# Two buffers for the loads of a middle attention, and an experts stage pipelined over groups, in a chain of sixteen stages

## The chip, the cores and the metric

The kernel runs on one core of one Trainium2 chip. The metric is the time of one execution on the device in microseconds (us), the median over several runs. One execution is also profiled; its span and its own time stand in the table below.

## What is computed

Four blocks follow each other on 32 sequences of 100 tokens with 128 channels (`x`), with a context of 1444 tokens per sequence (`ctx`) and one condition vector per sequence (`cond`). Blocks 0, 1 and 3 are attention blocks that the change does not edit. Block 2 is the one that matters here:

```python
nx = layer_norm(x, gamma, beta)
q, k, v = nx @ Wq, ctx @ Wk, ctx @ Wv
weights = softmax(q @ k.T * 128 ** -0.5)        # 100 x 1444, one head
evidence = weights @ v
combined = concatenate([nx, evidence, cond broadcast over the tokens])   # 3 x 128
probs = softmax(combined @ router_W + router_b)                # 3 experts
h = silu(combined @ e_w1[e] + e_b1[e])                         # 384 -> 256, per expert
routed = sum over e of probs[e] * (h @ e_w2[e] + e_b2[e])      # 256 -> 128
gate = sigmoid(silu(combined @ gate_w1 + gate_b1) @ gate_w2 + gate_b2)
x = x + gate * (routed @ out_w + out_b)
```

All of it is in float32.

## The kernel before, in words

`build` writes sixteen stages one after the other. A `Stage` has its own semaphores, its own SBUF tiles and the whole PSUM (`ps`, 8 banks of 512 columns); between stages all engines meet at a barrier. Within a stage each engine has a program of its own, and the order of the work is what these programs say, with waits on semaphores between them (`OPEN` is the count that a semaphore has at the start, and `at(n)` is `OPEN + n`). Nothing is reordered by a planner. `Chain` is a row of dependent instructions on one engine, each of which is waited for before the next.

The change edits two stages of block 2. The stage before them, `pre2`, has left `q` already multiplied by the key weights in `QT`, and `nx` in `KT`.

**`attend2`, the middle attention (lines 1333 to 1480)** works on one sequence (a batch `b`) at a time, 32 in all. Per batch SP loads the context twice: as channels (`ctx_channels`, 128 x 1444, line 1363, 722 KB) for the scores, and as tokens (`ctx_tokens`, 12 chunks of 121 tokens, line 1369 with 11 full chunks, 665.5 KB, and line 1371 with the last 113 rows, 56.5 KB) for the values. TensorE makes the scores in three spans (line 1387), turns the probabilities chunk by chunk (line 1394) and multiplies them with the tokens (line 1403). Its order is `scores(b + 1)`, then `values(b)` with the turns ahead of the products. DVE takes the maxima (line 1456), normalises (line 1468) and copies the result to `AT` (line 1472). ACT makes the exponentials (line 1427), copies the next `q` (line 1419) and evicts the turned probabilities (line 1436).

Each of the two context tiles has one buffer. So `load_channels(b)` waits until the scores of batch `b - 1` are done, and `load_tokens(b)` until the value products of `b - 1` are done. SP issues both kinds, in turn, on one queue:

```python
load_channels(0)
for b in range(NB - 1):
    load_channels(b + 1)
    load_tokens(b)
load_tokens(NB - 1)
```

**`experts` (lines 1482 to 1630)** works on a group of four sequences (400 tokens, `GT`), 8 groups in all. Its weights are loaded once ahead of the groups. Per group: TensorE multiplies the attended context with the value weights (line 1583); DVE puts `nx`, the evidence and the condition vector, repeated over 100 tokens, into `combined` (lines 1529 to 1533); TensorE makes the router's logits (line 1587) and then seven hidden tiles of 128 x 400 (line 1577, helper `over_inputs`): two for each of three experts and one for the gate, each as three products over the three parts of `combined`, in turn into PSUM banks 2 and 3. Meanwhile DVE and ACT make the softmax of the logits (lines 1537 to 1546, Exp in line 1622), and ACT makes Silu of each hidden tile with the bias of its column (line 1625). TensorE then multiplies the hidden tiles with the second layer, per sequence into one of banks 4 to 7 (lines 1605, 1607); DVE evicts them with the biases (lines 1552, 1553) and mixes the three experts by their probabilities (lines 1556, 1558, a chain of 12 instructions); TensorE turns the mixed rows into bank 2 (line 1610), ACT copies them out (line 1630), TensorE makes the output product into bank 3 (line 1614), and DVE adds the bias, multiplies by the gate (its Tanh in line 1628) and adds to `X` (lines 1563 to 1569). A float32 product counts as two MATMUL instructions in the profile.

Every group begins with a wait of TensorE on the last addition of the group before it (line 1582), so groups do not overlap.

Of the kernel before, what the change touches and what calls it, by code (L numbers as in the profile page):

```python
# [79 lines left out]
def build(nc, x, ctx_t, ctx_n, cond_t, weights, cols, rows, const, out, NB, last=99, probe=None):  # L80
    NG = NB // GB
    with ExitStack() as top:
# [1250 lines left out]
        def attend2():  # L1333
# [3 lines left out]
            with Stage("attend2") as st:  # L1337
                ps = st.ps
                q = st.sb("q", [P, TOK])
                xt = st.sb("ctx_channels", [P, CTX])  # L1340
                xn = st.sb("ctx_tokens", [KC, CHUNKS, P])
# [14 lines left out]
                with st.block() as block:  # L1356
                    @block.sync
                    def _(sp):
                        def load_channels(b):

                            sp.wait_ge(score_ps, at(b * 3))
                            sp.sem_inc(passed, 1)
                            sp.dma_start(xt[:, :], ctx_t[b]).then_inc(xt_in, 16)

                        def load_tokens(b):

                            sp.wait_ge(o_ps, at(b))
                            sp.sem_inc(passed, 1)
                            sp.dma_start(xn[:, 0:CHUNKS - 1, :],
                                         ctx_n[b, 0:(CHUNKS - 1) * KC, :].rearrange("(c p) d -> p c d", p=KC)).then_inc(xn_in, 16)  # L1370
                            sp.dma_start(xn[0:KLAST, CHUNKS - 1, :], ctx_n[b, (CHUNKS - 1) * KC:CTX, :]).then_inc(xn_in, 16)

                        load_channels(0)
                        for b in range(NB - 1):
                            load_channels(b + 1)
                            load_tokens(b)
                        load_tokens(NB - 1)

                    @block.tensor
                    def _(pe):  # L1380
                        def scores(b):
# [4 lines left out]
                            for t, (k0, n) in enumerate(spans):  # L1386
                                pe.matmul(ps[0:TOK, t, 0:n], q[:, :], xt[:, k0:k0 + n], start=True, stop=True).then_inc(score_ps, 1)

                        def values(b):
# [9 lines left out]
                            for c in range(CHUNKS):  # L1399
# [3 lines left out]
                                mm = pe.matmul(ps[:, 6, 0:TOK], xn[0:rows_of[c], c, :], probT[0:rows_of[c], c, :],  # L1403
# [78 lines left out]
        def experts():  # L1482
# [5 lines left out]
            with Stage("experts") as st:  # L1488
# [4 lines left out]
                hid = st.sb("hidden", [P, 7, GT])  # L1493
                probs = st.sb("probs", [TOK, GB, 3])
# [11 lines left out]
                w_in = st.sem("w_in")  # L1506
                ev_ps, comb_ready = st.sem("ev_ps"), st.sem("comb_ready")
# [10 lines left out]
                with st.block() as block:  # L1518
# [6 lines left out]
                    def _(dve):  # L1525
                        dve.wait_ge(w_in, OPEN + 32)
                        for g in range(NG):
# [4 lines left out]
                            dve.wait_ge(ev_ps, OPEN + g + 1)  # L1532
                            dve.tensor_copy(comb[:, 1, :], ps[:, 0, 0:GT]).then_inc(comb_ready, 1)
# [13 lines left out]
                                                   lrec[:, :].rearrange("p (k o) -> p k o", o=1).to_broadcast([TOK, GB, 3]), ALU.mult))  # L1547
                            for k in range(GB):
# [11 lines left out]

                            olink = Chain(dve, out_chain, g, 4)
# [8 lines left out]

                    @block.tensor
                    def _(pe):
                        pe.wait_ge(w_in, OPEN + 32)

                        def over_inputs(o, w0, width, dst_cols=None):
                            for i in range(3):
                                mm = pe.matmul(o, W[:, w0 + i * width:w0 + i * width + P], comb[:, i, :], start=(i == 0), stop=(i == 2))
                            return mm

                        for g in range(NG):  # L1580

                            pe.wait_ge(out_chain, OPEN + g * 4)
                            pe.matmul(ps[:, 0, 0:GT], W[:, n["wv"]:n["wv"] + P], AT[:, 0, bass.ds(g * GT, GT)], start=True, stop=True).then_inc(ev_ps, 1)
                            pe.wait_ge(comb_ready, OPEN + (g + 1) * 3)
                            for k in range(GB):
# [3 lines left out]
                            mm.then_inc(logit_ps, 1)  # L1589
                            for j in range(7):  # L1590
# [245 lines left out]
```

## Time and profile before

| | |
|---|---|
| time, median of 3 runs | 5694.65 us (5692.41 to 5703.82) |
| time of the profiled execution | 5695.68 us |
| its span | 5693.9 us |
| busy share PE, PEld, DVE, ACT, POOL | 80%, 47%, 69%, 52%, 34% |
| middle attention (`attend2`), first load to last copy | 3560.2 to 4039.9 |
| experts, first product to last addition | 4051.3 to 4377.7 |

PE is TensorE's matmul, PEld its weight loads, DVE VectorE, ACT ScalarE, POOL GpSimd; SPq is the queue of SyncE, which issues the DMAs. Busy shares are over the whole span, of which the three cross attentions of blocks 0, 1 and 3 take the most; what the two edited stages do is read from their own stretches. PEclk is the clock that TensorE was granted, as a share of 2.4 GHz; 0.50 is 1.2 GHz.

### The profile page before, as it was taken

Reading aid. Unit: us, or ns where it says so; the run is one execution under the profiler, and the core shown is the slowest. Engines: PE = TensorE matmul, PEld = TensorE weight load, DVE = VectorE, ACT = ScalarE, POOL = GpSimd, SP = SyncE. Lnnn points to the kernel's source line nnn. Section 1 sums busy time; section 2 is a strip of 40 time slices with the busy share of each in tenths; the row PEclk is TensorE's granted clock in tenths of the full one; section 3 lists DMA queues with packets and bytes.
Section 4 is the critical chain, followed back from the end, with each engine's and each line's share of the span. In section 5 each row is a group of like instructions: output and inputs, shape, how many; then the busy total and the mean of one; then the engine's idle time right before and its main releaser. Section 6 shows DMA issues by size and latency. Waiting matters only on the chain. (4 is left out here: it accounts for less than half of the span.)

```text
span 5693.9 us, 161443 instructions
## 1 busy us (share of the span) xinstructions
PE 4541.6 (80%) x65296; PEld 2675.4 (47%) x65296; DVE 3913.7 (69%) x7511; ACT 2966.0 (52%) x6431; POOL 1913.8 (34%) x2292
## 2 busy tenths in 40 slices
PE   4666999999974665999999976666687599999997
PEld 2333555555532433555555533455454355555553
DVE  2667888888743766888888854222223688888885
ACT  1223777777731222777777752222112277777775
POOL 2103333433202105555555500000000555555550
PEclk6557999999985566999999987777777699999999
DMA  1213444444300203444444410333100344444441
GB/s 31 43 22 77 102 112 97 104 112 96 67 7 18 42 15 83 96 96 96 96 96 96 90 24 1 104 104 98 43 0 1 83 96 96 95 95 94 96 95 32
DMA packets 417657, 406.29 MB, mean 71 GB/s; under 512 B 164532, under 2 KB 334388, under 8 KB 416664
## 3 DMA queue, kind: packets, MB, share of 16 engines
q1 hardware_dynamic: 416920, 395.97, 31.2%
q8 instruction: 523, 8.57, 0.7%
q14 instruction: 214, 1.75, 0.1%
HBM read 131.28 MB, written 2.25 MB: 23 GB/s over the span
## 5 line engine op out<-in xcount | busy, mean ns | idle before, releaser
L1264 DVE TRANSPOSE_TENSOR_REDUCE cross_block_max<-cross_psum 128x25 f32<-128x800 f32 x2304 | 2268.1, 1005 | 396.9 <-PE cross_psum L1072 356.9
L1204 ACT ACTIVATE cross_prob<-cross_psum 128x400 f32<-128x400 f32 x4608 | 2064.6, 501 | 457.0 <-PE cross_psum L1116 284.6
L1128 PE MATMUL cross_psum<-cross_prob,cross_v_and_ones 128*32 128x200 f32 x18432 | 1277.5, 348 | 77.5 <-DVEq L556 68.2
L1072 PE MATMUL cross_psum<-cross_q_packed,cross_k_packed 64*128 64x100 bf16 x18432 | 828.3, 209 | 131.2 <-DVE cross_block_max L1264 116.8
L1072 PEld LDWEIGHTS cross_psum<-cross_q_packed,cross_k_packed 64*128 64x128 bf16 x18432 | 479.6, 95 | 924.6 <-DVE cross_block_max L1264 479.7
L1116 PE MATMUL cross_psum<-cross_q_packed,cross_k_packed 64*128 64x100 bf16 x18432 | 820.1, 206 | 51.4 <-ACT cross_prob L1204 33.8
L1116 PEld LDWEIGHTS cross_psum<-cross_q_packed,cross_k_packed 64*128 64x128 bf16 x18432 | 545.3, 94 | 167.1 <-ACT cross_prob L1204 79.7
L1018 POOL CAST cross_k_part<-cross_k_rest 128x512 bf16<-128x512 f32 x288 | 176.2, 612 | 1256.0 <-ACT cross_k_rest L1177 1256.0
L1128 PEld LDWEIGHTS cross_psum<-cross_prob,cross_v_and_ones 128*32 128x32 f32 x18432 | 366.8, 108 | 279.7 <-DVEq L556 77.6
L1095 PE MATMUL cross_psum<-cross_ctx_channels,cross_w 128*128 128x512 f32 x576 | 342.5, 679 | 37.2 <-DMA cross_ctx_channels<-in_ctx_t 25.4
L1020 POOL TENSOR_TENSOR cross_k_rest<-cross_k_rest,cross_k_part 128x512 f32<-128x512 f32 x288 | 333.5, 1158 | 53.1 <-POOL cross_k_part L1021 35.5
L1023 POOL TENSOR_TENSOR cross_k_part<-cross_k_rest,cross_k_part 128x512 bf16<-128x512 f32 x288 | 333.4, 1158 | 52.1 <-POOL cross_k_part L1023 34.8
L748 ACT ACTIVATE self_prob<-self_psum 100x800 f32<-100x800 f32 x128 | 105.4, 836 | 459.2 <-PE self_psum L719 459.2
L1103 PE MATMUL cross_psum<-cross_w,cross_ctx_channels 128*128 128x128 f32 x2304 | 340.5, 293 | 0.0
L1103 PEld LDWEIGHTS cross_psum<-cross_w,cross_ctx_channels 128*128 128x128 f32 x2304 | 286.9, 196 | 89.2 <-issue 87.7
L1177 ACT ACTIVATE cross_k_rest<-cross_psum,bias_columns 128x512 f32<-128x512 f32 x288 | 197.9, 687 | 249.1 <-PE cross_psum L1095 249.1
L249 POOL MEMSET pre_ln_minus_half<- 100x4 f32 x4 | 0.4, 101 | 889.4 <-POOLq L130 889.4
L1403 PE MATMUL attend_psum<-attend_prob_turned,attend_ctx_tokens 121*128 121x100 f32 (+1 forms) x768 | 168.6, 416 | 149.9 <-DMA attend_ctx_tokens<-in_ctx_n 149.9
L1181 ACT ACTIVATE cross_v_and_ones<-cross_psum 128x512 f32<-128x512 f32 (+1 forms) x288 | 163.7, 568 | 227.7 <-PE cross_psum L1103 227.7
L699 PE MATMUL self_psum<-self_k_packed,self_q_packed 128*100 128x100 bf16 x1024 | 119.2, 294 | 147.3 <-DMA self_k_packed<-self_k_part 80.9
L1403 PEld LDWEIGHTS attend_psum<-attend_prob_turned,attend_ctx_tokens 121*128 121x128 f32 (+1 forms) x768 | 160.7, 321 | 155.4 <-DMA attend_ctx_tokens<-in_ctx_n 155.4
L1472 DVE COPY attn_channels<-attend_psum 128x100 f32<-128x100 f32 x32 | 8.4, 262 | 323.9 <-PE attend_psum L1403 323.9
(207 smaller groups left out, 5556.6 us busy)
## 6 DMA issues: line engine op xcount, KB each, us to landing
cross_k_packed<-cross_k_part SPq DMA_DIRECT2D x576, 384.0 KB
cross_ctx_tokens<-in_ctx_n SPq DMA_DIRECT2D x64, 704.0 KB, 4.6
attend_ctx_channels<-in_ctx_t SPq DMA_DIRECT2D x32, 722.0 KB, 7.5
cross_ctx_channels<-in_ctx_t SPq DMA_DIRECT2D x32, 704.0 KB, 5.3
attend_ctx_tokens<-in_ctx_n SPq DMA_DIRECT2D x32, 665.5 KB
cross_q_packed<-cross_q_part SPq DMA_DIRECT2D x576, 25.0 KB
self_q_packed<-self_q_part SPq DMA_DIRECT2D x192, 50.0 KB
self_k_packed<-self_k_part SPq DMA_DIRECT2D x192, 50.0 KB
```

The lines of the kernel that those rows point to most:

```text
L1018: klink(pool.tensor_copy(kp[0][:, k], krest[:, k]))
L1020: klink(pool.tensor_tensor(krest[:, k], krest[:, k], kp[0][:, k], ALU.subtract))
L1023: klink(pool.tensor_tensor(kp[2][:, k], krest[:, k], kp[1][:, k], ALU.subtract))
L1072: mm = pe.matmul(flat[:, o:o + TOK], kx[rn][rows, pr, k0:k0 + P], qx[rn][rows, pr, :], start=True, stop=True, tile_position=(a * SLOT, 0))
L1095: pe.matmul(ps[:, bank_of("K", u, t, r), :], W[:, 0:P], xt[:, t * TBLK:(t + 1) * TBLK], start=True, stop=True).then_inc(k_ps, 1)
L1103: mm = pe.matmul(ps[:, bank, c * P:(c + 1) * P], xt[:, k0:k0 + P], W[:, P:2 * P], start=True, stop=True)
L1116: mm = pe.matmul(ps[:, bank_of("S", u, a, r), i // 2 * TOK:(i // 2 + 1) * TOK], kx[rs][rows, pr, k0:k0 + P], qx[rs][rows, pr, :], start=Tr ...
L1128: mm = pe.matmul(ps[32 * j:32 * j + 32, SUM, half_ * 2 * TOK:(half_ + 1) * 2 * TOK], v[rv][:, c0:c0 + 32], prob[:, k % PROBS, :, j * TOK:( ...
L1177: act.activation(krest[:, t * TBLK:(t + 1) * TBLK], ps[:, bank_of("K", u, t, r), :], ACT.Identity, bias=col(bk)).then_inc(k_ready, 1)
L1204: act.activation(prob[:, k % PROBS, a, :], ps[:, bank_of("S", u, a, r), 0:GT], ACT.Exp, scale=ISQ).then_inc(prob_ready, 1)
L1264: dve.tensor_reduce(bmax[:, u, :], flat[:, base:base + 2 * GT].rearrange("p (k i) -> p k i", i=32), AX.X, ALU.max, apply_transpose=True).t ...
L1403: mm = pe.matmul(ps[:, 6, 0:TOK], xn[0:rows_of[c], c, :], probT[0:rows_of[c], c, :], start=(c == 0), stop=(c == CHUNKS - 1))
```

## The change

In `attend2` both context tiles get a second buffer (`xt[b % 2]`, `xn[b % 2]`). A load of channels for batch `b` now waits for the scores of batch `b - 2` in the place of `b - 1`, a load of tokens for the value products of `b - 2`; in addition each waits until the load before it of the same kind has landed. SP's order at the start is channels 0, channels 1, tokens 0.

In `experts` the part of the first layer that belongs to the condition vector is computed once for all 32 sequences ahead of the groups (seven small products into bank 1, with the biases added by DVE into `cond_bias`). The hidden tiles are then products over two parts of `combined`, and Silu takes its bias per sequence from `cond_bias`, so each hidden tile takes four calls of 128 x 100. The router still uses the three parts. The programs of TensorE, DVE and ACT are reordered: value, router and hidden of group `g + 1` stand ahead of the output of group `g`. Banks 2 and 3 are still shared by the hidden tiles and the output, so the turns of group `g` wait for all Silu calls of group `g + 1`.

The diff, cut to its core:

```diff
@@ attend2
-                xt = st.sb("ctx_channels", [P, CTX])
-                xn = st.sb("ctx_tokens", [KC, CHUNKS, P])
+                xt = [st.sb(f"ctx_channels{s}", [P, CTX]) for s in range(2)]
+                xn = [st.sb(f"ctx_tokens{s}", [KC, CHUNKS, P]) for s in range(2)]
...
                         def load_channels(b):
-                            sp.wait_ge(score_ps, at(b * 3))
+                            sp.wait_ge(score_ps, at((b - 1) * 3))
+                            sp.wait_ge(xt_in, at(b * 16))
...
                         def load_tokens(b):
-                            sp.wait_ge(o_ps, at(b))
+                            sp.wait_ge(o_ps, at(b - 1))
+                            sp.wait_ge(xn_in, at(b * 32))
...
                         load_channels(0)
-                        for b in range(NB - 1):
-                            load_channels(b + 1)
+                        load_channels(1)
+                        load_tokens(0)
+                        for b in range(1, NB):
+                            if b + 1 < NB:
+                                load_channels(b + 1)
                             load_tokens(b)
-                        load_tokens(NB - 1)
@@ experts, DVE
+                        dve.wait_ge(cond_ps, OPEN + 1)
+                        for j in range(7):
+                            dve.tensor_scalar(cbias[:, j, :], ps[:, 1, j * NB:(j + 1) * NB], col("eb1", j) if j < 6 else col("gb1"),
+                                              None, ALU.add).then_inc(cond_ready, 1)
...
+                        combined(0)
+                        link = router(0)
+                        for g in range(NG):
+                            if g + 1 < NG:
+                                combined(g + 1)
+                            mixed(g, link)
+                            if g + 1 < NG:
+                                link = router(g + 1)
+                            output(g)
@@ experts, TensorE
-                            pe.wait_ge(out_chain, OPEN + g * 4)
...
+                        for j in range(7):
+                            w0, width = w1_of(j)
+                            mm = pe.matmul(ps[:, 1, j * NB:(j + 1) * NB], W[:, w0 + 2 * width:w0 + 2 * width + P], COND[:, :], start=True, stop=True)
+                        mm.then_inc(cond_ps, 1)
...
+                                for i in range(2):
+                                    mm = pe.matmul(ps[:, 2 + j % 2, 0:GT], W[:, w0 + i * width:w0 + i * width + P], comb[:, i, :], start=(i == 0), stop=(i == 1))
...
+                        def output(g):
+                            pe.wait_ge(hid_ready, OPEN + min(g + 2, NG) * 7)
...
+                        value(0)
+                        router(0)
+                        hidden(0)
+                        for g in range(NG):
+                            if g + 1 < NG:
+                                value(g + 1)
+                            experts_out(g)
+                            if g + 1 < NG:
+                                router(g + 1)
+                                hidden(g + 1)
+                            output(g)
@@ experts, ACT
-                                act.activation(hid[:, j, :], ps[:, 2 + j % 2, 0:GT], ACT.Silu,
-                                               bias=col("eb1", j) if j < 6 else col("gb1")).then_inc(hid_ready, 1)
+                                for k in range(GB):
+                                    s = slice(k * TOK, (k + 1) * TOK)
+                                    ins = act.activation(hid[:, j, s], ps[:, 2 + j % 2, s], ACT.Silu,
+                                                         bias=cbias[:, j, g * GB + k:g * GB + k + 1])
+                                ins.then_inc(hid_ready, 1)
...
+                        front(0)
+                        for g in range(NG):
                             act.wait_ge(gp_ready, OPEN + (g + 1) * GB)
                             act.activation(gt[:, :, :], gp[:, :, :], ACT.Tanh, scale=0.5).then_inc(tanh_ready, 1)
+                            if g + 1 < NG:
+                                front(g + 1)
                             act.wait_ge(rT_ps, OPEN + g + 1)
                             act.activation(rT[:, :], ps[:, 2, 0:GT], ACT.Copy).then_inc(rT_ready, 1)
```

## Rows read from the trace of the kernel before

**Rows 1.** Windows of both stages: us, busy time (instructions), clock, DMA.
```profile
3560.20:4039.90 479.70, 319.90 (x1344) 247.00 (x1344) 125.53 (x352) 112.31 (x353) 0.00 (x0) 0.72 0.38 99
4051.30:4377.70 326.40, 258.88 (x1088) 176.42 (x1088) 93.06 (x264) 63.25 (x95) 0.00 (x0) 0.79 0.00 1
```

**Rows 2.** Waits of the attention: engine, line, releaser, us, times, longest.
```profile
PE attend_psum L1403 <- DMA attend_ctx_tokens<-in_ctx_n: 149.9, 32, 5.9
```

**Rows 3.** Timeline of one batch of the attention: start, us, engine, line.
```profile
3774.49 0.30 SPq L1369 DMA_DIRECT2D attend_ctx_tokens<-in_ctx_n  x1
...
3777.08 1.41 PE L1394 MATMUL attend_psum<-constants,attend_prob_normal 100*121 100x100 f32 x12
...
3783.85 5.44 PE L1403 MATMUL attend_psum<-attend_prob_turned,attend_ctx_tokens 121*128 121x100 f32 x24 [5.36 <-DMA attend_ctx_tokens<-in_ctx_n]
```

**Rows 4.** Timeline at the head of the attention: TensorE's work.
```profile
3572.58 4.92 PE L1387 MATMUL attend_psum<-attend_ctx_channels,attend_q 128*100 128x484 f32 x6 [4.44 <-DMA attend_ctx_channels<-in_ctx_t]
...
3579.58 2.92 PE L1403 MATMUL attend_psum<-attend_prob_turned,attend_ctx_tokens 121*128 121x100 f32 x24 [0.84 <-DMA attend_ctx_tokens<-in_ctx_n]
...
3582.34 2.59 PE L1387 MATMUL attend_psum<-attend_ctx_channels,attend_q 128*100 128x484 f32 x6
```

**Rows 5.** Timeline of the last batch of the attention.
```profile
4025.16 0.29 SPq L1369 DMA_DIRECT2D attend_ctx_tokens<-in_ctx_n  x1
...
4026.34 2.72 PE L1394 MATMUL attend_psum<-constants,attend_prob_normal 100*121 100x100 f32 x12 [1.28 <-DVE attend_prob_normal L1468]
...
4034.19 5.44 PE L1403 MATMUL attend_psum<-attend_prob_turned,attend_ctx_tokens 121*128 121x100 f32 x24 [5.12 <-DMA attend_ctx_tokens<-in_ctx_n]
```

**Rows 6.** Windows of 1 us: last tokens, and the end of channels.
```profile
4028.00:4029.00 1.00, 1.00 (x6) 0.81 (x5) 0.00 (x0) 0.55 (x2) 0.00 (x0) 0.50 0.83 152
...
4031.00:4032.00 1.00, 0.00 (x0) 0.00 (x0) 0.00 (x0) 0.00 (x0) 0.00 (x0) 0.50 0.07 18
...
3784.00:3785.00 1.00, 1.00 (x5) 1.00 (x6) 0.00 (x0) 0.00 (x0) 0.00 (x0) 0.50 0.06 23
```

**Rows 7.** Tile of the channels: SP's issue (min/median/max) and the landing.
```profile
L1363 SPq DMA_DIRECT2D attend_ctx_channels<-in_ctx_t x32: 328/1984/3227, 3560.1 to 3998.9; - x32
...
DMA to landing us min/median/max: 3.9/7.5/8.8
```

**Rows 8.** Timeline of one group of the experts.
```profile
4091.64 1.70 PE L1583 MATMUL experts_psum<-attn_channels,experts_w 128*128 128x400 f32 x2 [2.30 <-DVE x_tokens L1569]
...
4094.01 4.16 PE L1587 MATMUL experts_psum<-experts_w,experts_combined 128*100 128x3 f32 x24 [0.67 <-DVE experts_combined L1533]
...
4098.04 16.71 PE L1577 MATMUL experts_psum<-experts_combined,experts_w 128*128 128x400 f32 x42
...
4098.42 0.17 DVE L1539 TENSOR_REDUCE experts_logit_max<-experts_logits 100x4 f32<-100x12 f32 x1
...
4098.82 0.21 ACT L1622 ACTIVATE experts_probs<-experts_logits 100x12 f32<-100x12 f32 x1 [10.27 <-DVE experts_logits L1540]
...
4115.43 1.56 PE L1605 MATMUL experts_psum<-experts_w,experts_hidden 128*100 128x128 f32 x12 [0.69 <-ACT experts_hidden L1625]
...
4122.55 0.28 DVE L1556 TENSOR_SCALAR experts_routed<-experts_expert_out,experts_probs 100x128 f32<-100x128 f32 x1
...
4126.92 0.43 DVE L1563 TENSOR_SCALAR experts_gate<-experts_gate_tanh 100x512 f32<-100x512 f32 x1
...
4127.96 2.03 PE L1614 MATMUL experts_psum<-experts_w,experts_routed_turned 128*100 128x128 f32 x8 [0.59 <-ACT experts_routed_turned L1630]
...
4132.30 1.70 PE L1583 MATMUL experts_psum<-attn_channels,experts_w 128*128 128x400 f32 x2 [2.31 <-DVE x_tokens L1569]
```

**Rows 9.** Groups of ACT's instructions: shapes, count, busy us, mean ns, idle.
```profile
L270 ACT ACTIVATE pre_ln_h<-pre_psum,modulation 128x100 f32<-128x100 f32 x96 | 33.8, 432 | 90.6 <-PE pre_psum L260 90.6
L1625 ACT ACTIVATE experts_hidden<-experts_psum,bias_columns 128x400 f32<-128x400 f32 x56 | 33.2, 594 | 88.3 <-PE experts_psum L1577 88.3
...
L1622 ACT ACT_TABLE_LOAD x7 | 9.0, 1283 | 0.1
```

More of the change, by code:

```diff
@@ L1493, in experts @@
                 hid = st.sb("hidden", [P, 7, GT])
+                cbias = st.sb("cond_bias", [P, 7, NB])
                 probs = st.sb("probs", [TOK, GB, 3])
@@ L1526, in _, with combined @@
                         dve.wait_ge(w_in, OPEN + 32)
-                        for g in range(NG):
+                        dve.wait_ge(cond_ps, OPEN + 1)
+                        for j in range(7):
+                            dve.tensor_scalar(cbias[:, j, :], ps[:, 1, j * NB:(j + 1) * NB], col("eb1", j) if j < 6 else col("gb1"),
+                                              None, ALU.add).then_inc(cond_ready, 1)
+                        def combined(g):
+                            dve.wait_ge(ev_ps, OPEN + g + 1)
+                            dve.tensor_copy(comb[:, 1, :], ps[:, 0, 0:GT]).then_inc(comb_ready, 1)
                             dve.tensor_copy(comb[:, 0, :], KT[:, bass.ds(g * GT, GT)]).then_inc(comb_ready, 1)
@@ L1547, in _, with mixed @@
                                                    lrec[:, :].rearrange("p (k o) -> p k o", o=1).to_broadcast([TOK, GB, 3]), ALU.mult))
+                            return link
+                        def mixed(g, link):
                             for k in range(GB):
@@ L1573, in _, with w1_of, value, router @@
                         pe.wait_ge(w_in, OPEN + 32)
[L1575 to L1580, printed above, removed]
-                            pe.wait_ge(out_chain, OPEN + g * 4)
+                        def w1_of(j):
+                            return (n["w1"] + (j // 2) * 6 * P + (j % 2) * P, 2 * P) if j < 6 else (n["gw1"], P)
+                        for j in range(7):
+                            w0, width = w1_of(j)
+                            mm = pe.matmul(ps[:, 1, j * NB:(j + 1) * NB], W[:, w0 + 2 * width:w0 + 2 * width + P], COND[:, :], start=True, stop=True)
+                        mm.then_inc(cond_ps, 1)
+                        def value(g):
                             pe.matmul(ps[:, 0, 0:GT], W[:, n["wv"]:n["wv"] + P], AT[:, 0, bass.ds(g * GT, GT)], start=True, stop=True).then_inc(ev_ps, 1)
+                        def router(g):
                             pe.wait_ge(comb_ready, OPEN + (g + 1) * 3)
+                            if g == 0:
+                                pe.wait_ge(cond_ready, OPEN + 7)
+                            else:
+                                pe.wait_ge(lchain, OPEN + (g - 1) * 3 + 1)
                             for k in range(GB):
@@ L1589, in _, with hidden @@
                             mm.then_inc(logit_ps, 1)
+                        def hidden(g):
                             for j in range(7):
@@ L1602, in _ @@
                                 bank = ps[0:TOK, 4 + k, :]
+                                pe.wait_ge(gp_ready, OPEN + max(g - 1, 0) * GB + (k + 1 if g else 0))
                                 for e in range(3):
@@ L1616, in _, with front @@
                             mm.then_inc(out_ps, 1)
+                        value(0)
[9 more added lines that the diff above has]
+                            output(g)
                     @block.scalar
                     def _(act):
-                        for g in range(NG):
+                        def front(g):
                             act.wait_ge(lchain, OPEN + (g + 1) * 3)
```

28 lines of the change are left out of this document (16 added, 12 removed).

## The prediction

> **What bounds the kernel now.** I read the two stages that the change edits by their stretches first: the middle attention (attend2) lasts 479.7 us, the experts 326.4 us, and in both TensorE works for about two thirds to four fifths of the time at a mean granted clock of 0.72 and 0.79 [rows 1]. The rest of the 5693.9 us is not edited. In the list of waits of the attention, TensorE's large wait is for the tokens: 149.9 us over 32 batches [rows 2]. The timeline of one batch shows why. When the value products of a batch end, SP issues the next tokens (3774.49). Scores and transposes take until 3778.5, and then TensorE stands until 3783.85, 9.36 us after that issue [rows 3]. One buffer makes it so: a load can't start before its predecessor has been read, and the next reading waits for the whole load.
>
> Three more views give the pieces. TensorE's work of a batch at the 2.4 GHz level is 2.59 (scores) + 1.41 (transposes) + 2.92 (values) = 6.9 us, and at 1.2 GHz 4.92 + 2.72 + 5.44 = 13.1 us [rows 3, 4, 5]. DVE and ACT are busy for 125.53 / 32 = 3.9 and 112.31 / 32 = 3.5 us per batch [rows 1] and set nothing. The last batch loads tokens with no channels beside them, and from its issue (4025.16) to the first value product (4034.19) it is still 9.03 us [rows 5]: so the tokens are slow by themselves. In windows of 1 us that load moves 152 GB/s at a DMA share of 0.83, and then for about three us only 18 GB/s at a share of 0.07, about one engine of 16 [rows 6].
>
> The Trainium skill ("DMA: Bandwidth & Descriptors", "Why a DMA increments its semaphore by 16 and not by 1") says that a DMA from SP runs on the largest number of engines up to 16 that divides both sides' outer dimension; that is 11 for 121 partitions and 1 for the 113 rows of the last piece. The trace agrees for the last piece (share 0.07); the rule speaks against the change, since a second buffer puts no further engine on this load.
>
> In the experts nothing is loaded; one group of 400 tokens runs through one chain, 40.66 us from one evidence product to the next (4091.64 to 4132.30) [rows 8].
>
> **The change, part by part.** *Attention.* Loads of channels may start two batches ahead, and those of tokens too, but each waits until the one before it of its kind has landed. So loads of tokens stand in a chain. A link is the time from issue to use, 9.36 and 9.03 us, mean 9.2 [rows 3, 5]; that SP is woken as fast as TensorE is assumed. Channels share the engines: 722 KB over 16 engines is 45 KB on each, at the 23 GB/s of the one engine that still moves them after the tokens are in [rows 6] 2.0 us. On the engine that also moves the last piece of the tokens these 2.0 us come between two token loads. Part of them falls between a landing and the first bytes of the next load, when that engine has nothing else to do. So the surcharge is between 0 and 2.0; I take 0.2, nearest to the row in which the load beside channels is only 0.3 slower than the one alone, and a cycle of 9.4 us. Head: channels 0 land after 3.9 us [rows 7] before anything else is issued; tokens 0 then stand behind channels 1, between 0 and 3.9, I take 2.0. Tail: 5.4 for the last values [rows 5] and 0.4. Sum 3.9 + 2.0 + 32 x 9.4 + 5.8 = 312.5 us, **167 us less**. This holds while TensorE needs less than 9.4: with 6.9 and 13.1 at the two levels that is a share of over 0.6 of its work at 2.4 GHz. Now the mean 0.72 [rows 1] means some 0.44 of the time; with the idle 5.4 us cut to about 2 I expect more. The wait added on SP (landing of the predecessor) has behind it only the other kind of load, which has a whole cycle of slack.
>
> *Experts, removed.* 14 of 42 first-layer matmuls per group, at 16.71 / 42 = 0.40 us each [rows 8] 5.6 us.
>
> *Experts, added.* Once per run 14 small matmuls, by the 24 of the router 4.16 / 24 = 0.17 us each [rows 8], 2.4 us, and seven short DVE additions at 0.17 to 0.2 each (one of the logits' steps takes 0.17 [rows 8]); together 3.8 us on the path. Per group, 28 Silu calls of 128x100 in the place of 7 of 128x400: by the same shape in the norm 33.8 / 96 = 0.35 us each when they follow each other, so 1.41 us per layer where 0.594 stood [rows 9].
>
> The Trainium skill ("VectorE: DVE Perf Modes", "The TRN2 errata — SBUF-src ops pay a fixed extra latency per instruction") gives ScalarE 172 cycles and one per element out of PSUM at 1.2 GHz; an estimate by that is 0.91 us per layer instead of 0.48. It too speaks against splitting, but its price is lower than that of the row, which I use; by the page a period would be 3.5 us shorter.
>
> *Experts, moved.* The front of group g+1 (evidence, router, first layer) runs between products and output of group g. The new chain of one period, counted from the end of the output product: evidence 1.3 (1.70 at the low clock), expert products and evictions 4115.43 to 4122.55 = 7.1, mixing 4122.55 to 4126.92 = 4.4 [rows 8]; then the logits on DVE, which are queued behind the mixing, 0.6 by three short operations of 0.17 and their gaps; Exp 0.21 [rows 8] and a table load 1.28 [rows 9]; seven Silu layers at 1.41 and 0.06 for the hand-over, 10.3; output transposes and copy, which wait for all seven layers because they use the same banks, 1.5 (1.0 from 4126.92 to 4127.96, and three transposes no longer hidden); product 2.0. That is 28.7 us. The closing additions and the copies of the next group (2.3 + 1.3) lie beside the products; the router's 4.16 [rows 8] lies beside the mixing. Without that cover it would cost up to 4.2 more. To 28.7 comes the clock: after the thin router and the wait for Silu the first layers run at 1.2 GHz, where a product of 400 columns takes 4.92 / 6 x 400 / 484 = 0.68 us by the scores [rows 4], four of them 2.7 us against 1.47; I count two such, 2.4 us, and take 31 us. Ends: 28.7 with the clock up, and 43 if it stays low (evidence 1.7, products twice 7.1, router 4.2, layers 7 x 2.7, output 4.1). Sum: first front 24 (3.8 + 1.7 + 1.3 + 4.2 + 2.1 + 10.9), 7 x 31 = 217, last group 17.3: 258 us, **68 us less**.
>
> *Sum.* 5695.68 - 167 - 68 = 5460.7 for the profiled execution, which lies 1.0 above the median of 5694.65: about **5460 us**.
>
> **The rivals.**
> 1. The channels' rows stand in series with the tokens on the one shared engine: a cycle of 9.2 + 2.0 = 11.2 us, 58 us more, 5518. For it: the engine with the last piece does work on both kinds [rows 6]. Against it: 0.3 us between the loads with and without channels. This is what the rule on engine numbers would make of it; its number here comes from the rows. Chance 0.20.
> 2. TensorE stays at 2.4 GHz through both stages and loads take 9.0: 28.7 per group and 9.0 per batch, 29 us less, about 5431; some us less if Silu comes out below the row, 5410. Chance 0.13.
> 3. TensorE stays at 1.2 GHz: 13.1 per batch and 43 per group, attention 431 and experts about 344, 5664. For it: both stages keep thin stretches. Against: TensorE's work stands closer together than today, when 0.72 and 0.79 are granted [rows 1]. Chance 0.08.
> 4. The change doesn't do what it says: the waits on landings keep loads apart and a batch stays at 14.7; only the experts gain, 5627. Chance 0.04.
> 5. Slower: on SP's one queue each kind of load waits for the other, so that a batch pays tokens 9.2 + channels 7.5 + a blocked issue of 3.2 [rows 7] = 19.9 us; attention 649, 101 us more than now in all, 5796. It decides once a cycle exceeds (479.7 + 68 - 11.7) / 32 = 16.8 us. Against it: today both kinds are in flight together within 15 us. Chance 0.03.
>
> **How the numbers follow.** The forecast has 0.50, with a range of its own from 5435 to 5485 (cycle 9.0 to 9.7, period 29 to 33). With rivals 1 and 2 it makes 0.83, so the range is 5410 to 5540, the upper end being rival 1 with a period of 33. 0.02 is left for mixtures near no change. 0.2% (11 us) is about what a measurement of this kernel can tell from no change; faster 0.96, same 0.01, slower 0.03.
>
> **What would show it.** Right: token issues some 9.4 us apart, TensorE still waiting for tokens but for about 2 us per batch, attention near 313 us; in the experts some 31 us between evidence products, Silu in rows of four at 0.35 us, mixing and router side by side. Wrong: issues 11 us apart or more (rival 1 or 5), no wait for tokens at all (TensorE is the bound: rival 3), or a low granted clock through the experts with periods above 40.

## The result, and the profile after

The changed kernel takes 5405.26 us (median, 5398.44 to 5410.04) where the kernel before took 5693.53 in the same session: a ratio of 0.9488 (0.9475 to 0.9501), 288 us less, and 5 us below the low end of the predicted range. The profiled execution took 5400.56 us, its span is 5398.4. Line numbers from here on are those of the changed kernel.

The windows of both stages, with the columns of [rows 1]:

```profile
3554.70:3841.00 286.30, 244.60 (x1344) 185.86 (x1344) 125.58 (x352) 113.67 (x353) 0.00 (x0) 0.87 0.58 166
...
3852.60:4081.00 228.40, 184.16 (x990) 131.13 (x990) 91.59 (x270) 88.04 (x263) 0.00 (x0) 0.90 0.00 1
```

The attention fell from 479.7 to 286.3 us, 193 less; the forecast was 312.5. The experts fell from 326.4 to 229.2 us (the last addition ends at 4081.8), 97 less; the forecast was 258. Both granted clocks rose, 0.72 to 0.87 and 0.79 to 0.90. The rest of the span, which the change does not edit, is 5 us shorter (4887.8 to 4882.9); it varies by some 15 us between the runs below.

The attention's wait for tokens, which was 149.9 us in 32 waits [rows 2], and two batches of its timeline (start, us, engine, line; in brackets the idle time before and its releaser):

```profile
PE attend_psum L1407 <- DMA attend_ctx_tokens<-in_ctx_n: 31.0, 21, 2.5
```

```profile
3706.35 0.30 SPq L1371 DMA_DIRECT2D attend_ctx_tokens<-in_ctx_n  x1
...
3707.25 2.89 PE L1407 MATMUL attend_psum<-attend_prob_turned,attend_ctx_tokens 121*128 121x100 f32 x24
...
3710.16 2.64 PE L1391 MATMUL attend_psum<-attend_ctx_channels,attend_q 128*100 128x484 f32 x6
...
3712.63 1.41 PE L1398 MATMUL attend_psum<-constants,attend_prob_normal 100*121 100x100 f32 x12
...
3714.69 2.92 PE L1407 MATMUL attend_psum<-attend_prob_turned,attend_ctx_tokens 121*128 121x100 f32 x24 [0.65 <-ACT attend_prob_turned L1442]
3714.72 0.30 SPq L1371 DMA_DIRECT2D attend_ctx_tokens<-in_ctx_n  x1
...
3723.66 0.30 SPq L1371 DMA_DIRECT2D attend_ctx_tokens<-in_ctx_n  x1
```

In 24 of the 31 cases a token load is issued within 0.05 us of the value products that read its predecessor, as at 3714.72 above: both wait for the same landing, so the loads stand in a chain, as forecast, and pace the attention. In the other seven, as at 3706.35, the landing comes first and the products follow 0.4 to 3.9 us later, after other work of TensorE. The gaps are 8.37 and 8.94 us here and 8.64 in the mean of all 31 (forecast 9.4). In [rows 3] the next issue came only after those products. TensorE's wait for tokens is 31.0 / 32 = 1.0 us per batch, where the forecast had about 2.

The experts from one evidence product to the next, which was 40.66 us [rows 8]:

```profile
3873.62 0.83 PE L1615 MATMUL experts_psum<-attn_channels,experts_w 128*128 128x400 f32 x2
...
3874.93 1.56 PE L1654 MATMUL experts_psum<-experts_w,experts_hidden 128*100 128x128 f32 x12 [0.47 <-ACT experts_hidden L1693]
...
3881.17 2.20 PE L1626 MATMUL experts_psum<-experts_w,experts_combined 128*100 128x3 f32 x24
...
3882.04 0.28 DVE L1573 TENSOR_SCALAR experts_routed<-experts_expert_out,experts_probs 100x128 f32<-100x128 f32 x1
...
3886.42 0.17 DVE L1550 TENSOR_TENSOR experts_logits<-experts_psum,experts_rows 100x12 f32<-100x12 f32 x1
...
3887.03 0.21 ACT L1688 ACTIVATE experts_probs<-experts_logits 100x12 f32<-100x12 f32 x1 [2.94 <-DVE experts_logits L1553]
...
3888.55 1.99 ACT L1693 ACTIVATE experts_hidden<-experts_psum,experts_cond_bias 128x100 f32<-128x100 f32 x8
...
3889.65 8.55 PE L1642 MATMUL experts_psum<-experts_combined,experts_w 128*128 128x400 f32 x20 [3.49 <-ACT experts_hidden L1693]
...
3898.24 1.05 ACT L1693 ACTIVATE experts_hidden<-experts_psum,experts_cond_bias 128x100 f32<-128x100 f32 x4 [0.30 <-PE experts_psum L1642]
3899.34 0.57 PE L1663 MATMUL experts_psum<-constants,experts_routed 100*128 100x100 f32 x4 [1.14 <-ACT experts_hidden L1693]
...
3900.50 1.12 PE L1667 MATMUL experts_psum<-experts_w,experts_routed_turned 128*100 128x128 f32 x8 [0.59 <-ACT experts_routed_turned L1705]
...
3901.46 0.83 PE L1615 MATMUL experts_psum<-attn_channels,experts_w 128*128 128x400 f32 x2
```

The chain is the forecast's, piece by piece: evidence 1.3, products and evictions 7.1, mixing 4.4, logits 0.6, Exp and table load 1.5, Silu of seven tiles 10.7, turns and copy 1.2, product 1.0. The period is 27.84 here and 27.3 in the five that follow (forecast 31).

### The profile page after: what moved, and what is told of

Its sections match the earlier page's. It is cut to its first block and busy times, and to the rows that moved or that the text cites. A ratio compares the mean times of both kernels' runs of the same rounds, so it can differ in the third digit from the quotient of the medians.

```text
span 5398.4 us, 161458 instructions
## 1 busy us (share of the span) xinstructions
PE 4386.2 (81%) x65198; PEld 2565.7 (48%) x65198; DVE 3911.3 (72%) x7518; ACT 2993.9 (55%) x6599; POOL 1914.3 (35%) x2292
## 3 DMA queue, kind: packets, MB, share of 16 engines
q8 instruction: 522, 8.55, 0.7%
## 5 line engine op out<-in xcount | busy, mean ns | idle before, releaser
L1002 POOL TENSOR_TENSOR cross_ctx_tokens<-cross_ctx_tokens,cross_mean_rstd 128x512 f32<-128x512 f32 x192 | 212.0, 1104 | 15.1
L1086 PE MATMUL cross_psum<-constants,cross_ctx_tokens 128*128 128x128 f32 x768 | 133.9, 300 | 97.2 <-POOL cross_ctx_tokens L1002 91.4
L998 POOL TENSOR_TENSOR cross_ctx_tokens<-cross_ctx_tokens,cross_rstd 128x512 f32<-128x512 f32 x192 | 206.1, 1074 | 12.0 <-POOL cross_mean_rstd L993 12.0
```

What stands on the lines that cost most here:

```text
L998: pool.tensor_tensor(xn[:, c, :], xn[:, c, :], rstd[:, c].rearrange("p (c o) -> p c o", o=1).to_broadcast([P, 4, P]), ALU.mult).then_inc(s ...
L1002: pool.tensor_tensor(xn[:, c, :], xn[:, c, :], mrstd[:, c].rearrange("p (c o) -> p c o", o=1).to_broadcast([P, 4, P]), ALU.subtract).then_ ...
```

## The experiments

Theory at the start: the halves are independent; the attention is a chain of token loads, which became faster than before because the second buffers moved the tile in SBUF. By the compiled program's addresses the token buffer of before lies 96 bytes past a multiple of 256, the two of after at multiples of 256. Rivals: the load is faster since it is issued earlier or beside less; TensorE's clock made the gain.

**Each half alone.** `e1_attend_only` has the new `attend2` and the old `experts`, `e2_experts_only` the reverse.

> The attention's half of the change alone, experts as before. If the two halves add up: attention some 286 us long instead of 480, experts still 326, about 5500 us in all. If one half helped the other (TensorE's clock carried over a stage border, say), the sum of what the two halves save alone differs from 288 us by more than 10.

> The experts' half alone, attention as before. If the halves add up: experts about 97 us shorter, attention still 480, about 5597 us. Else as for the run before.

One run each: 5509.59 and 5616.87 us. The windows of the new attention in the first and of the new experts in the second:

```profile
3561.00:3851.60 290.60, 246.98 (x1344) 187.35 (x1344) 125.52 (x352) 113.48 (x353) 0.00 (x0) 0.86 0.58 164
```

```profile
4063.10:4293.90 230.80, 185.30 (x990) 131.51 (x990) 92.39 (x271) 87.85 (x263) 0.00 (x0) 0.90 0.00 1
```

290.6 against 286.3, and 230.8 against 229.2: each new stage takes alone what it takes in the changed kernel, to within 5 us. The totals add up less well. Against the 5699.52 us of the kernel before in that session the halves save 190 and 83 us, 273 together, which is 16 short of the 288 and past the 10 that the expectation had set as a sign that one half helps the other. In `e2_experts_only` the attention that it does not edit took 486.0 us, 6 more than in [rows 1], and the stages outside the two took 4898 us, 15 more than in the changed kernel. With one run each it is not settled whether the halves help each other; what is in doubt is 16 of the 288 us.

**The place of the token buffers.** Four kernels only shift tiles. `e3_tokens_shifted` and `e10_tokens_64` move the buffers of after by 32 and 64 bytes; `e4_before_aligned` and `e11_before_256` move the one of before by 32 (to 128 past a multiple of 256) and by 160 (to a multiple of 256). A second pad keeps the tiles behind at their offsets modulo 64. By the compiled programs' addresses the channels' tiles stay where they were. The edit of e3:

```diff
+                st.sb("pad0", [P, 8])
                 xn = [st.sb(f"ctx_tokens{s}", [KC, CHUNKS, P]) for s in range(2)]
+                st.sb("pad1", [P, 8])
```

> The changed kernel with the token buffers 32 bytes further in SBUF (32 past a multiple of 64, as in the kernel before; now both start at a multiple of 64). Theory 1, the place of the buffers made the token loads faster: cycle back from 8.64 to about 9.3 us, attention about 307, 5426 us. Theory 2, a load is faster because loads follow each other without a pause: no change, 5405 within 6.

> The kernel before with its one token buffer moved by 32 bytes, to a multiple of 64. Theory 1: the load from issue to use falls from 9.3 to about 8.7 us, 32 times, so 5673 us. Theory 2: no change, 5693 within 6.

> The changed kernel with its token buffers moved by 64 bytes in SBUF, so that they begin at odd multiples of 64 (they were at multiples of 256; moved by 32 the token issues stood 9.98 us apart and the run took 5452). Theory 64 (what counts is whether a row of 512 bytes begins at a multiple of 64): issues 8.6 us apart as in the changed kernel, packets of 33 ns, total 5400 to 5410. Theory wide (larger multiples count): issues 9.0 to 9.9 us apart, packets of 35 to 39 ns, total 5415 to 5450.

> The kernel before with its one token buffer moved by 160 bytes to a multiple of 256 (moved by 32, to an odd multiple of 128, it gave 469.0 us of attention, 14.33 per batch, packets of 36.3 ns and 5683). Theory 64: the same again, 14.3 per batch, total 5680 to 5687. Theory wide: packets of about 33 ns as in the changed kernel, 13.9 to 14.1 per batch, total 5668 to 5677.

| kernel | buffers | past a multiple of 256 | attention | us per batch | ns per packet | time, ratio to before |
|---|---|---|---|---|---|---|
| before | 1 | 96 | 479.7 | 14.72 | 38.2 | |
| e4 | 1 | 128 | 469.0 | 14.33 | 36.3 | 5683.17, 0.9971 (0.9961 to 0.998) |
| e11 | 1 | 0 | 439.1 | 13.40 | 33.2 | 5650.55, 0.9913 (0.9899 to 0.9928) |
| e3 | 2 | 32 | 329.3 | 9.98 | 38.7 | 5452.53, 0.9564 (0.955 to 0.9579) |
| e10 | 2 | 64 | 317.6 | 9.63 | 36.7 | 5444.69, 0.9554 (0.9539 to 0.9568) |
| after | 2 | 0 | 286.3 | 8.64 | 32.8 | 5405.26, 0.9488 (0.9475 to 0.9501) |

A batch is the mean gap between two issues of tokens. A packet is one row of 512 bytes; the column has the mean over the trace between 3600 and 3780 us. The same code gave 14.91 per batch in `e2_experts_only` where before has 14.72, and 8.74 in `e1_attend_only` where after has 8.64, so differences of 0.2 are noise.

The windows of e3, and the timeline of a batch of e11:

```profile
3556.70:3886.00 329.30, 259.81 (x1344) 199.11 (x1344) 125.52 (x352) 112.90 (x353) 0.00 (x0) 0.83 0.57 144
```

```profile
3776.79 0.30 SPq L1371 DMA_DIRECT2D attend_ctx_tokens<-in_ctx_n  x1
...
3784.97 5.44 PE L1405 MATMUL attend_psum<-attend_prob_turned,attend_ctx_tokens 121*128 121x100 f32 x24 [4.25 <-DMA attend_ctx_tokens<-in_ctx_n]
```

With one buffer, tokens one load at a time and the order as before, the same load takes 8.18 us from issue to use where it took 9.36 [rows 3]; in the mean of all batches but the first it is 8.17 against 9.31. The batch falls from 14.72 to 13.40 with one buffer, from 96 past to 0, and from 9.98 to 8.64 with two, from 32 past to 0, and the packets become faster by 5 to 6 ns in both. So the place acts by itself, and the rival that a load is faster since it is issued earlier or beside less falls. The rival of TensorE's clock falls for the attention, as the loads set its pace; in the experts the clock has a part (see e8 below). That the two differences are so close (1.32 and 1.34) is in part chance, as they start from different places; no run has two buffers at 96 past. The theory held; its size was off (e3 loses some 45 us, not 21, and e11 gains more than expected), and "64" fell, since 64 and 128 past a multiple of 256 bring only a part of the gain.

The Trainium skill ("DMA: Bandwidth & Descriptors", "How a descriptor splits into AXI transactions") tells, by the vendor's account and of reading, that a transaction of up to 256 B must start at a multiple of 256 and that what is fetched ahead of the start still costs beats of 32 B. An estimate by this for a row of 512 bytes is two transactions and 16 beats at a multiple of 256, and three transactions and 17, 18, 19 or 20 beats at 32, 64, 96 or 128 past one. The runs agree that multiples of 256 are the fast places, though here it is the side that is written that moves. They do not follow the estimate among the other places: 64 past is faster than 32 past (9.63 against 9.98 us per batch), and 128 past faster than 96 past (14.33 against 14.72). Why the other places differ stays open.

**What is left of a token load.** `e5_tail_spread` splits the last 113 rows of the changed kernel into 112 and 1; `e6_two_in_flight` gives each buffer a semaphore of its own and drops the wait for the landing of the load before. The edit of e5, cut to its core (the counts that are waited for go from 32 to 48 per batch):

```diff
-  sp.dma_start(xn[b % 2][0:KLAST, CHUNKS - 1, :], ctx_n[b, (CHUNKS - 1) * KC:CTX, :]).then_inc(xn_in, 16)
+  t0 = (CHUNKS - 1) * KC
+  sp.dma_start(xn[b % 2][0:112, CHUNKS - 1, :], ctx_n[b, t0:t0 + 112, :]).then_inc(xn_in, 16)
+  sp.dma_start(xn[b % 2][112:KLAST, CHUNKS - 1, :], ctx_n[b, t0 + 112:CTX, :]).then_inc(xn_in, 16)
```

and the edit of e6 for the tokens (that for the channels is alike):

```diff
-  sp.wait_ge(xn_in, at(b * 32))
-  ... .then_inc(xn_in, 16)
+  ... .then_inc(xn_in[b % 2], 16)
-  pe.wait_ge(xn_in, at((b + 1) * 32))
+  pe.wait_ge(xn_in[b % 2], at((b // 2 + 1) * 32))
```

> The changed kernel with the last 113 token rows loaded as 112 rows and one row. Theory A, the last piece on one engine is what a token load takes longest for: the stretch of some 2.7 us at a DMA share of 0.07 is gone, a load takes about 6 us, TensorE's 7.0 to 7.4 us per batch sets the cycle, attention about 235 us, 5355 us. Theory B, the bytes as a whole set the cycle (1.4 MB per batch at what the engines can move together): cycle stays within 0.4 of 8.6, 5395 to 5410 us.

> The changed kernel with a semaphore per buffer, so that a load no longer waits for the landing of the load before it. Theory A, the one engine that carries a share of the first piece, the whole last piece and a share of the channels is never idle (4.3 + 2.7 + 1.8 = 8.8 us per batch): cycle between 8.3 and 8.8, 5395 to 5410 us. Theory C, the wait for the landing sets the cycle, as my forecast had it: cycle falls to TensorE's 7.0 to 7.4, 5355 us.

e5 took 5356.26 us, ratio 0.9403 (0.9389 to 0.9417), the best kernel of all, 49 us below the changed one; e6 5392.33, ratio 0.9471 (0.9455 to 0.9487). Windows of both, and e5's wait for tokens:

```profile
3557.30:3796.50 239.20, 219.56 (x1344) 165.87 (x1344) 125.54 (x352) 114.17 (x353) 0.00 (x0) 0.96 0.79 199
```

```profile
3558.30:3827.30 269.00, 234.24 (x1344) 176.71 (x1344) 125.53 (x352) 113.20 (x353) 0.00 (x0) 0.91 0.63 177
```

```profile
PE attend_psum L1409 <- DMA attend_ctx_tokens<-in_ctx_n: 7.3, 14, 1.3
```

e5's batches are 7.17 us apart, near TensorE's 6.9 at 2.4 GHz [rows 3, 4]; PE is busy 219.6 of 239.2 us and the wait for tokens is 7.3 us in all. TensorE and the loads are now nearly level: in 21 of the 31 cases the next load is still issued within 0.05 us of the value products, which start when their tokens land, so the loads have not left the chain. The small last piece of a load, 113 of 1444 rows, had held each batch for 1.5 us (8.64 to 7.17).

The Trainium skill ("DMA: Bandwidth & Descriptors", "Why a DMA increments its semaphore by 16 and not by 1") has a DMA run on the largest number of engines up to 16 that divides the outer dimension of both sides: by this 112 rows go over 16 engines, and 113 over one. The trace agrees as far as it goes: the stretch at a share of 0.07 [rows 6] is gone with the split (see e12 below).

e6's batches are 8.11 apart, between both theories and nearer to A. So the wait for the landing costs 0.5 us per batch. What holds the other 0.9 above e5's batch is not that wait; the loaded engine of theory A is the likely cause, but no run splits the piece and drops the wait together. By the totals alone e6 is not clear of the changed kernel, as the intervals overlap; the two attentions differ by 17 us, where the same code differed by 4 (286.3 and 290.6).

`e12_before_spread` makes the same split in the kernel before.

> The kernel before (one buffer each) with the last 113 rows of the tokens loaded as 112 and 1. Theory A (the one engine with the 113 rows ends the load, as in the changed kernel): its stretch of about three us at a DMA share of 0.07 goes, a load takes 6.4 to 7.0 us instead of 9.2, a batch 12.0 to 12.5 us instead of 14.7, total 5610 to 5635. Theory R (the first piece, of 512-byte rows at an uneven place, or the channels beside it ends the load almost as late): a load takes 8 us or more, a batch over 13.4, total above 5655. So the split alone would be worth 65 to 85 us of the 193 that the attention gained.

5625.17 us (5602.47 to 5641.97), ratio 0.9857 (0.9832 to 0.9882), and 12.89 us per batch in the profiled run, which is the slowest of the four. Its last load of tokens, with no channels beside it, and the end of that load in windows of 1 us:

```profile
3969.17 0.31 SPq L1369 DMA_DIRECT2D attend_ctx_tokens<-in_ctx_n  x1
...
3976.47 5.44 PE L1405 MATMUL attend_psum<-attend_prob_turned,attend_ctx_tokens 121*128 121x100 f32 x24 [3.39 <-DMA attend_ctx_tokens<-in_ctx_n]
```

```profile
3974.00:3975.00 1.00, 0.00 (x0) 0.00 (x0) 0.00 (x0) 0.00 (x0) 0.00 (x0) 0.50 0.81 141
3975.00:3976.00 1.00, 0.00 (x0) 0.00 (x0) 0.00 (x0) 0.00 (x0) 0.00 (x0) 0.50 0.28 51
```

The three us at a share of 0.07 are gone, as theory A has it, and the total is A's. The load is not: it takes 7.30 us here, where [rows 5] has 9.03, and 7.8 in the mean of all batches but the first, between A (6.4 to 7.0) and R (8 or more); the batch is 0.4 above A's. So the split takes 1.5 to 1.7 us off a load, and what is left of it still takes over 7. The spread between the runs of e12, wider than of any other kernel here, was not followed up.

**The two parts of the experts.** `e8_pipeline_only` has the new order without the condition part (three products per hidden tile, one Silu of 400 columns). `e9_condition_only` has the condition part in the order of before; other than its expectation says, it was run with the new attention, so only its experts' stretch is compared. `e7_whole_silu` is the changed kernel with one Silu call per tile; it gives all four sequences of a group the condition of the first, and so leaves out the condition part of three. The core of each edit, e7, e8 and e9 in turn:

```diff
-  for k in range(GB):
-      ins = act.activation(hid[:, j, s], ps[:, 2 + j % 2, s], ACT.Silu, bias=cbias[:, j, g * GB + k:g * GB + k + 1])
+  ins = act.activation(hid[:, j, :], ps[:, 2 + j % 2, 0:GT], ACT.Silu, bias=cbias[:, j, g * GB:g * GB + 1])
```

```diff
-  for i in range(2):
+  for i in range(3):
       mm = pe.matmul(ps[:, 2 + j % 2, 0:GT], W[:, w0 + i * width:w0 + i * width + P], comb[:, i, :], ...)
-  ... Silu four times with cbias ...
+  act.activation(hid[:, j, :], ps[:, 2 + j % 2, 0:GT], ACT.Silu, bias=col("eb1", j) if j < 6 else col("gb1"))
```

```diff
+  for g in range(NG):
+      pe.wait_ge(out_chain, OPEN + g * 4)
+      value(g); router(g); hidden(g); experts_out(g); output(g)
```

> The changed kernel with one Silu call of 128x400 per hidden tile, with the condition bias of the group's first sequence for all four (the other three sequences' condition parts are left out). Theory S, the two banks and TensorE's four products pace the layers (1.33 and the hand-over): 1.35 to 1.40 us per layer stays, gain under 6 us, 5400 to 5405. Theory T, the split Silu is on the path with its 1.05 against 0.59: 7 x 0.46 x 8 = 26 us less, 5379.

> The changed kernel without the condition part: three products per hidden tile again, one Silu of 128x400 with the column's bias, the new order kept. If TensorE's products pace the layers, each layer takes 2.0 us instead of 1.35 to 1.40, 7 x 0.63 = 4.4 us more per group and 3 to 4 us less at the start: experts 30 us longer, 5435 us. If the new order alone made the gain, 5405.

> The kernel before with the condition part of the first layer alone: taken once, two products per hidden tile, Silu in four calls, but one group after the other as before (attention as before). Theory P (the saving is what the prediction counted): 14 of 42 first-layer matmuls at 0.40 us are 5.6 us per group, less 0.5 for the longer last Silu and 3.8 once, so the experts fall from 326.4 to about 290 us, total about 5658. Theory T (the shorter products are given back, by the wait for four Silu calls per tile and by a lower granted clock): less than half of that, the experts at 308 to 326, total 5676 to 5695. If the condition part is worth only some 8 us in the changed kernel because of the new order there, P holds here; if it is worth little in any order, T.

e7 took 5395.51 us, ratio 0.947 (0.9456 to 0.9484); one run of e8 took 5413.33 and one of e9 5477.55. The experts' windows of e7, e8 and e9:

```profile
3863.80:4082.70 218.90, 180.11 (x990) 130.91 (x990) 92.38 (x271) 62.53 (x95) 0.00 (x0) 0.91 0.00 1
```

```profile
3855.30:4092.90 237.60, 207.90 (x1088) 146.34 (x1088) 91.19 (x264) 62.50 (x95) 0.00 (x0) 0.96 0.00 1
```

```profile
3856.60:4158.10 301.50, 226.57 (x990) 156.04 (x990) 93.56 (x271) 88.61 (x263) 0.00 (x0) 0.73 0.00 1
```

The new order alone makes 89 of the 97 us (326.4 to 237.6), the condition part alone 25 (to 301.5, between P and T, at a clock of 0.73 where [rows 1] has 0.79), and on top of the new order only 8. Before and e8 have the same 1088 matmuls in this stage, which are busy for 258.9 us at a granted clock of 0.79 before [rows 1] and for 207.9 at 0.96 in e8: 51 us less. So the new order overlaps work, and TensorE runs it at a higher clock; how the 89 us divide between the two, no run separates. Whole Silu (e7) takes 10 us from the changed kernel's experts, past theory S (under 6) and far from T (26). Why the condition part adds so little is told by the first layers after the wait for Silu. The timeline of e8:

```profile
3922.49 10.34 PE L1628 MATMUL experts_psum<-experts_combined,experts_w 128*128 128x400 f32 x30 [1.69 <-ACT experts_hidden L1677]
...
3926.83 0.59 ACT L1677 ACTIVATE experts_hidden<-experts_psum,bias_columns 128x400 f32<-128x400 f32 x1 [1.42 <-PE experts_psum L1628]
3928.84 0.59 ACT L1677 ACTIVATE experts_hidden<-experts_psum,bias_columns 128x400 f32<-128x400 f32 x1 [1.42 <-PE experts_psum L1628]
```

The same stretch of e7:

```profile
3926.28 6.98 PE L1642 MATMUL experts_psum<-experts_combined,experts_w 128*128 128x400 f32 x20 [3.03 <-ACT experts_hidden L1691]
...
3929.28 0.59 ACT L1691 ACTIVATE experts_hidden<-experts_psum,experts_cond_bias 128x400 f32<-128x400 f32 x1 [0.75 <-PE experts_psum L1642]
3930.62 0.60 ACT L1691 ACTIVATE experts_hidden<-experts_psum,experts_cond_bias 128x400 f32<-128x400 f32 x1 [0.75 <-PE experts_psum L1642]
```

The stretch of the group before it in e7:

```profile
3899.95 8.68 PE L1642 MATMUL experts_psum<-experts_combined,experts_w 128*128 128x400 f32 x20 [3.04 <-ACT experts_hidden L1691]
```

And the window of this stretch in the changed kernel, whose matmuls are the row 3889.65 above:

```profile
3889.60:3899.30 9.70, 8.55 (x20) 4.24 (x20) 0.00 (x0) 6.19 (x24) 0.00 (x0) 0.84 0.00 0
```

Tiles follow each other every 2.01 us with six matmuls (e8) and every 1.34 with four (e7), and Silu waits for PE: TensorE paces them, at 0.335 us per matmul. So theory S has the pace right, and so has the expectation of e8, but its 30 us are only 8. Only five of the seven tiles come after the wait; two are made beside the mixing. So the condition part removes 10 matmuls or 3.36 us of that stretch (10.34 to 6.98). Of this the changed kernel gives back 1.57 us by the clock: its 20 matmuls take 8.55 us, after an idle time of 3.49, at a granted clock of 0.84, where those of e7 at 3926.28 take 6.98 at 1.00. In its later groups they take 8.64 to 8.73. The split of Silu takes another 0.91: the first Silu, on which TensorE waits, ends 1.10 after its start instead of 0.65, and the last, on which the turns wait, takes 1.05 instead of 0.59. 0.7 to 0.9 us are left; the periods differ by 0.7 (28.0 against 27.3, seven of them), and the front of the first group by 3.0 (24.0 against 21.0): the 8 us.

The low clock in this stretch is not the work of the split alone. In e7, with whole Silu, the 20 matmuls take 6.98 or 6.99 us in three of seven groups and 8.68 to 9.85 in the other four, after an idle time of 3.03 or 3.04 each time; what decides between them stays open. In e8 they take 10.34, at full clock, in every group, after an idle time of 1.69.

## Why the prediction missed, point by point

The forecast of 5460.7, less 26.2 in the attention (312.5 to 286.3), less 29.1 in the experts (258.3 to 229.2), less the 5 that the rest varied, is the 5400.5 that was profiled. The direction, the chain of token loads and the order of the experts' chain were right. Two steps failed, and they erred to the same side: the link of the token chain, whose size was wrong (item 1), and the layers of Silu with the output behind them (items 4 to 6), where the wrong engine was taken to set the pace and the output was priced at the low clock. Either of the two errors alone would have left the time inside the range, at about 5434 or 5432.

1. **A link of the token chain, "the time from issue to use, 9.36 and 9.03 us, mean 9.2".** This step failed: it carried the duration of a load over to a tile that the change itself moves. At a multiple of 256 the same load takes 8.2 us (e11), and a batch 1.3 less. That SP is woken as fast as TensorE, which the prediction assumed, held to 0.05 us.
2. **"The surcharge is between 0 and 2.0; I take 0.2."** Too small. At the tile's new place a batch takes 8.64 where a load, one at a time, takes 8.2 (e11), a surcharge of some 0.4; at 32 past (e3) it takes 9.98, a surcharge of some 0.8 if a load there takes the 9.2 of before, which no run shows by itself. The cycle of 11.2 us that rival 1 made of it did not come, but the slow last piece on which it rests is real (e5, 1.5 us per batch). Steps 1 and 2 offset each other in part.
3. **Share of the second buffers.** Without the place they are worth about 150 of the 193 us (479.7 to 329.3 in e3; forecast 167), and the place makes some 43. This is an estimate, as e3 lies at 32 past a multiple of 256 and before at 96.
4. **Silu, "seven layers at 1.41 and 0.06", with 2.4 of clock, 12.7.** This step failed too: measured 10.7. The row of the norm [rows 9] has the shape but not the pace: four Silu calls here take 1.05 us in a row. The norm's calls carry a scale and a bias, the Silu calls only a bias; whether that is the cause, no run shows. TensorE, not ACT, paces the tiles, at 1.34 by the matmuls and 1.38 from one Silu to the next, so 1.41 was near the truth for another reason. The estimate by the Trainium skill ("VectorE: DVE Perf Modes", "The TRN2 errata — SBUF-src ops pay a fixed extra latency per instruction"), 0.91 per layer, is nearer to 1.05 than the row was. With it the period would have come out at 27.5, but by luck, since Silu does not set the pace.
5. **Output, 1.5 + 2.0.** Measured 1.2 + 1.0: the 2.03 of [rows 8] came from a stretch at the lower clock, and the changed kernel runs the output right behind dense first layers.
6. **Clock, two layers at 1.2 GHz, 2.4.** It drops after the wait for Silu as forecast, but costs 1.57. Items 4 and 5, of which this is a part, make 3.3 of the 3.6 us by which the period was too long.
7. **Evidence, products, mixing, logits, Exp, 14.9 us in all.** Measured 14.9.
8. **Removed products, 5.6 us per group.** Counted rightly, but in the new order they are worth 0.7 per period net (e8); the new order makes the gain.
9. **The range.** Its low end let neither a batch below 9.0 nor a period below 28.7, both taken as floors but for "some us less" in rival 2; both were undercut together. Rival 2's times (5431, 5410) were nearest, but its cause was not there: the clock stayed at 0.87 and 0.90. Only its aside on Silu below the row came true. Rivals 3, 4 and 5 fell.

That e3 lands at 5452, close to the forecast of 5460, is no confirmation: its attention is 17 us above the forecast and its experts 28 below.

## What to carry to other kernels

When a change adds or resizes a tile, look where in SBUF the tiles behind it come to lie, and treat the duration of a load into them as new. Take the price of an instruction from the row of the same operation, ask which engine paces the stretch, and take the durations for a denser stretch from rows at the clock that it will have. A DMA with an awkward number of rows can hold a whole pipeline: splitting 113 rows into 112 and 1 was worth more here than all the condition products.

## What was not expected of the hardware

A load of 12 x 512 bytes per partition took 8.2 us at a multiple of 256 bytes in SBUF and 9.3 at 96 past one, and per batch the two-buffer kernel took 8.64, 9.63 and 9.98 us at 0, 64 and 32 past. The source names no address, so the place does not show there. And with the last piece spread (e5), DMA's busy share in the attention rose from 0.58 to 0.79 while the batch fell from 8.64 to 7.17 us.
